# Causal attention: projections moved into the stream of heads, and fewer unread matrix multiplications

### Which function is being tuned?

```python
def _L1_attn_b_ref(x, Wq, Wk, Wv, Wo, bo):     # 16 heads of 8, sequence 512, batch 4, width 128
    b, s, _ = x.shape
    def to_heads(t):
        return t.reshape(b, s, H, HD).transpose(0, 2, 1, 3)
    Q = to_heads(x @ Wq)
    K = to_heads(x @ Wk)
    V = to_heads(x @ Wv)
    scale = 1.0 / jnp.sqrt(jnp.asarray(HD, x.dtype))
    scores = jnp.einsum('bhqd,bhkd->bhqk', Q, K) * scale
    causal_mask = jnp.triu(jnp.ones((s, s), dtype=bool), k=1)
    scores = jnp.where(causal_mask, jnp.asarray(-1000000.0, scores.dtype), scores)
    weights = jax.nn.softmax(scores, axis=-1)
    attn = jnp.einsum('bhqk,bhkd->bhqd', weights, V)
    attn = attn.reshape(b, s, D_OUT)
    return attn @ Wo + bo

# reference: x is (4, 512, 128); six layers come before this one, one after it
    x = x + _L1_attn_b_ref(_layernorm(x, axis=-1), ...)
```

### What was edited?

- Only four projections of 512 columns (queries and keys of the first two groups) run ahead of the stream. The other 28 become jobs of the ring: those of group i + 2 stand in the first two units of group i, one in each, between the two pairs of maxima on TensorE. ScalarE evicts one between its two exponentials of the unit, and VectorE completes it behind the third maximum.
- A projection's eviction and completion now have 512 columns, not 1,024.
- VectorE takes the values, rows and residual behind three maxima of a unit, not two; TensorE takes the values' projection behind the first two maxima.
- Of the eight unread full-array multiplications per group two are kept, before the third head's maximum in the first and the fourth set of maxima of a group (tiles 0 and 1).

```diff
         c_pt = WK[:, 0:6144].rearrange("p (c j s) -> p c j s", c=C_RING, j=4)
         c_va = WK[:, 6144:10240].rearrange("p (c t h n) -> p c t h n", c=2, t=T, h=H1)
         c_k = WK[:, 10240:14336].bitcast(F16).rearrange("p (c s) -> p c s", c=NG)
-        c_h = WK[:, 14336:15360].bitcast(F16).rearrange("p (c u s) -> p c u s", c=2, u=2)
+        c_h = WK[:, 14336:14848].bitcast(F16).rearrange("p (c s) -> p c s", c=2)
         c_qm = WK[:, 15360:15872].bitcast(F16).rearrange("p (c s) -> p c s", c=2)
...
+        def proj_unit(s):
+            i, half = divmod(s, T)
+            return 2 * (i + 2) + half if half < 2 and 0 <= i < NG - 2 else None
+
+        def between(s):
+            found = [(kind, n) for kind, n in (("v", v_unit(s)), ("proj", proj_unit(s)), ("row", row_unit(s)),
+                                               ("out", out_unit(s))) if n is not None]
+            assert len(found) < 2
+            return found
+
+
+
+        pe_jobs, dve_jobs = [], []
         for s in range(FIRST_UNIT, LAST_UNIT + 1):
-            for kind, n in (("v", v_unit(s)), ("max", s + C_AHEAD), ("row", row_unit(s)), ("out", out_unit(s)),
-                            ("max", s + C_AHEAD)):
-                if n is not None and (kind != "max" or n < CU):
-                    job_no.setdefault((kind, n), len(job_kind))
-                    job_kind += [(kind, n)] * (2 if kind == "max" else 1)
-        job_no["out", NB - 1] = len(job_kind)
-        job_kind += [("out", NB - 1)]
-
-        def job_index(kind, n, j=0):
-
-            first = job_no[kind, n]
-            return first + j + sum(k[0] != "max" for k in job_kind[first:first + 4] if j >= 2)
+            four = [("max", s + C_AHEAD, j) for j in range(4)] if s + C_AHEAD < CU else []
+            pe_jobs += four[:2] + between(s) + four[2:]
+            dve_jobs += four[:3] + between(s) + four[3:]
+        pe_jobs.append(("out", NB - 1))
+        dve_jobs.append(("out", NB - 1))
+
+        def ready_count(*job):
+
+            return sum(k[0] != "proj" for k in pe_jobs[:pe_jobs.index(job) + 1])
+
+        def read_count(*job):
+
+            return sum(k[0] not in ("proj", "out") for k in dve_jobs[:dve_jobs.index(job) + 1])
+
+        def job_bank(*job):
+
+            return JOB_BANKS[pe_jobs.index(job) % 3] if job not in FIRST_JOBS else FIRST_JOBS.index(job)
+
+        FIRST_JOBS = [("proj", i) for i in range(4)]
...
-            def bank_of(k):
-
-                if k >= 3:
-                    kind, n = job_kind[k - 3]
+            def bank_of(*job):
+
+                before = pe_jobs.index(job) - 3
+                if before >= 0:
+                    kind, n = pe_jobs[before][:2]
                     if kind == "out":
                         pe.wait_ge(x_done, at[p] + n + 1)
+                    elif kind == "proj":
+                        pe.wait_ge(c_parts_done, n + 1)
                     else:
-                        pe.wait_ge(c_job_read, sum(other[0] != "out" for other in job_kind[:k - 2]))
-                return JOB_BANKS[k % 3]
+                        pe.wait_ge(c_job_read, read_count(*pe_jobs[before]))
+                return job_bank(*job)
 
             def project(i):
-                w, G0 = (cq_w, ck_w)[i % 2], 2 * (i // 2)
-                if i >= 4:
-                    pe.wait_ge(c_parts_done, i - 3)
-                for u in range(2):
-                    g = (G0 + u) % GROUPS
-                    ins = nc.tensor.matmul(P[:, 2 * (i % 4) + u, :], w[:, 128 * g:128 * g + 128], xn[:, G0 // GROUPS, :],
-                                           start=True, stop=True)
-                ins.then_inc(c_proj_ready, 1)
+                G, w = i // 2, (cq_w, ck_w)[i % 2]
+                g = G % GROUPS
+                bank = bank_of("proj", i) if i >= 4 else job_bank("proj", i)
+                nc.tensor.matmul(P[:, bank, :], w[:, 128 * g:128 * g + 128], xn[:, G // GROUPS, :],
+                                 start=True, stop=True).then_inc(c_proj_ready, 1)
 
...
                 G, t = max_tile(m)
                 lo, w = 32 * j, 128 * (t + 1)
-                bank = bank_of(job_index("max", m, j))
-                if j % 2 == 0:
+                if j == 0 and m % T == 0:
+                    pe.wait_ge(c_parts_done, 2 * G + 2)
+                bank = bank_of("max", m, j)
+                if j == 2 and m % T in (0, 3):
                     nc.tensor.matmul(P[:, bank, :], c_k[:, G, 0:128], c_k[:, G, :], start=True, stop=True)
                 nc.tensor.matmul(P[:, bank, 0:w], c_q[lo:lo + 32, G, 128 * t:w], c_k[lo:lo + 32, G, 0:w],
                                  start=True, stop=True).then_inc(c_job_ready, 1)
...
-            for i in range(NG):
+            for i in range(4):
                 project(i)
-            pe.wait_ge(c_parts_done, NG)
             for s in range(FIRST_UNIT, LAST_UNIT + 1):
                 if 0 <= s < CU:
                     scores(s, 0)
-                if v_unit(s) is not None:
-                    project_values(v_unit(s))
                 if s + C_AHEAD < CU:
                     maxima(s + C_AHEAD, 0)
                     maxima(s + C_AHEAD, 1)
+                if v_unit(s) is not None:
+                    project_values(v_unit(s))
+                if proj_unit(s) is not None:
+                    project(proj_unit(s))
...
                     act.wait_ge(c_parts_done, i - 1)
+                bank = job_bank("proj", i)
                 if i % 2 == 0:
-                    ins = nc.scalar.activation(c_h[:, 0, :, :], P[:, proj_banks(i), :], ACT.Copy)
+                    ins = nc.scalar.activation(c_h[:, 0, :], P[:, bank, :], ACT.Copy)
                 else:
-                    ins = nc.scalar.activation(c_h[:, 1, :, :], P[:, proj_banks(i), :], ACT.Identity, bias=col("one_row"))
+                    ins = nc.scalar.activation(c_h[:, 1, :], P[:, bank, :], ACT.Identity, bias=col("one_row"))
                 ins.then_inc(c_high_done, 1)
...
             for G in range(NG):
                 b, g = G // GROUPS, G % GROUPS
                 for t in range(T):
                     exponent(G, t, 0)
+                    if proj_unit(T * G + t) is not None:
+                        high(proj_unit(T * G + t))
                     exponent(G, t, 1)
...
             def parts(i):
                 dve.wait_ge(c_high_done, i + 1)
-                G0 = 2 * (i // 2)
-                nc.vector.scalar_tensor_tensor(out=(c_q, c_k)[i % 2][:, G0:G0 + 2, :], in0=c_h[:, i % 2, :, :],
-                                               scalar=(LOW_Q, LOW_K)[i % 2], in1=P[:, proj_banks(i), :],
+                nc.vector.scalar_tensor_tensor(out=(c_q, c_k)[i % 2][:, i // 2, :], in0=c_h[:, i % 2, :],
+                                               scalar=(LOW_Q, LOW_K)[i % 2], in1=P[:, job_bank("proj", i), :],
                                                op0=ALU.mult, op1=ALU.add).then_inc(c_parts_done, 1)
 
             def take_values(b):
...
-            for i in range(NG):
+            for i in range(4):
                 parts(i)
             for s in range(FIRST_UNIT, LAST_UNIT + 1):
+                if s + C_AHEAD < CU:
+                    for j in range(3):
+                        maxima(s + C_AHEAD, j)
                 if v_unit(s) is not None:
                     take_values(v_unit(s))
-                if s + C_AHEAD < CU:
-                    maxima(s + C_AHEAD, 0)
-                    maxima(s + C_AHEAD, 1)
+                if proj_unit(s) is not None:
+                    parts(proj_unit(s))
                 if row_unit(s) is not None:
                     add_rows(row_unit(s))
                 if out_unit(s) is not None:
                     residual(out_unit(s))
                 if s + C_AHEAD < CU:
-                    maxima(s + C_AHEAD, 2)
                     maxima(s + C_AHEAD, 3)
             residual(NB - 1)
 
```

More of the change, by code:

```diff
@@ L1662, in st_banks @@
             return 2 * pair, 2 * pair + 1
-        def proj_banks(i):
-            return slice(2 * (i % 4), 2 * (i % 4) + 2)
         def max_tile(m):
@@ L1683, in row_unit @@
             return G + 1 if t == T - 1 and 0 <= G + 1 < NG else None
-        job_no, job_kind = {}, []
-        for s in range(FIRST_UNIT, LAST_UNIT + 1):
-            for kind, n in (("v", v_unit(s)), ("max", s + C_AHEAD), ("row", row_unit(s)), ("out", out_unit(s)),
-                            ("max", s + C_AHEAD)):
-                if n is not None and (kind != "max" or n < CU):
-                    job_no.setdefault((kind, n), len(job_kind))
-                    job_kind += [(kind, n)] * (2 if kind == "max" else 1)
-        job_no["out", NB - 1] = len(job_kind)
-        job_kind += [("out", NB - 1)]
-        def job_index(kind, n, j=0):
-            first = job_no[kind, n]
-            return first + j + sum(k[0] != "max" for k in job_kind[first:first + 4] if j >= 2)
+        def proj_unit(s):
[7 more added lines that the diff above has]
+        pe_jobs, dve_jobs = [], []
```

(75 more changed lines are left out.)

### What did one profiled run look like?

One profiled execution on the slowest core, in us unless ns is written; L12 is line 12 of the kernel. 1 busy time (PEld: TensorE's weight loads), 2 busy tenths in 40 slices (PEclk: granted clock), 3 DMA queues, 4 the chain that ended last, 5 costly groups with the idle time before them and its releaser, 6 DMA issues.

```text
span 1754.1 us, 26513 instructions
## 1 busy us (share of the span) xinstructions
PE 1326.5 (76%) x8624; PEld 655.8 (37%) x8624; DVE 1048.1 (60%) x1920; ACT 884.9 (50%) x1609; POOL 894.6 (51%) x734
## 2 busy tenths in 40 slices
PE   4666640996999999999852976770989999964396
PEld 1211120883223223232232864340875222213386
DVE  5899973674765766667172756453545676636153
ACT  6666630554665665656351543530764355543283
POOL 4777836561675766657424656016571122324474
PEclk8899865998999999999875987885999698986699
DMA  9999911229999900000022220001221011110223
GB/s 250 143 84 157 2 48 53 74 62 185 108 107 136 3 1 1 1 1 1 0 112 59 75 84 7 0 5 55 74 67 41 7 37 31 36 38 23 60 81 100
DMA packets 237533, 105.65 MB, mean 60 GB/s; under 512 B 107618, under 2 KB 229090, under 8 KB 236388
## 3 DMA queue, kind: packets, MB, share of 16 engines
q1 hardware_dynamic: 227428, 83.45, 36.4%
q0 software_dynamic: 9984, 20.60, 3.5%
HBM read 35.79 MB, written 68.21 MB: 59 GB/s over the span
## 4 chain that ended last, share of the span: by engine, by line
PE 60%; DVE 12%; POOL 11%; issue 9%; ACT 4%; DMA 3%; SPq 1%; POOLq 0%; ACTq 0%; DVEq 0%
PE P L480 13%; PE P L1255 7%; POOL s_slots L1047 5%; PE P L1239 5%; POOL WK L365 4%; PE P L1780 3%; PE P L896 3%; PE P L1214 2%; PE P L1242 2%; DVE WK L1910 2%; PE P L917 2%; PE P L895 2%; PE P L897 2%; PE P L1740 2%; PE P L1270 2%
## 5 line engine op out<-in xcount | busy, mean ns | idle before, releaser
L1053 POOL DMA_INDIRECT s_outs<-WK x184 | 215.4, 1170 | 148.1 <-ACT WK L969 112.0
L1390 POOL TENSOR_TENSOR WK<-WK 128x1024 f32<-128x1024 f32 x96 | 234.9, 2447 | 49.5 <-ACT WK L1340 49.1
L1430 DVE TENSOR_REDUCE y<-P 128x2 f16<-128x1024 f32 x128 | 157.3, 1229 | 121.9 <-PE P L1214 121.9
L1047 POOL DMA_INDIRECT s_slots<-WK x128 | 125.4, 980 | 113.2 <-DVE WK L788 76.6
L480 PE MATMUL P<-WK,w_hl 128*128 128x256 f16 (+1 forms) x1380 | 175.2, 282 | 3.2 <-issue 1.6
L1340 ACT ACTIVATE WK<-P 128x512 f32<-128x512 f32 x256 | 139.0, 595 | 61.3 <-PE P L1242 60.8
L365 POOL TENSOR_TENSOR WK<-WK 128x512 f32<-128x512 f32 x64 | 129.7, 2029 | 53.1 <-DVE WK L407 53.1
L852 PE MATMUL P<-ident_h,WK 128*128 128x128 f16 x368 | 38.2, 230 | 142.7 <-DMA WK<-s_slots 141.2
L480 PEld LDWEIGHTS P<-WK,w_hl 128*128 (+1 forms) x1380 | 133.9, 106 | 30.3 <-issue 12.1
L1910 DVE CUSTOM_DVE_ANT_0 WK<-P,WK 128x128 bf16<-128x128 f32 (+3 forms) x256 | 112.1, 488 | 52.9 <-PE P L1741 52.1
L1889 POOL TENSOR_SCALAR_AFFINE_SELECT WK<-WK 128x256 f32<-128x256 f32 x128 | 52.1, 408 | 178.0 <-ACT WK L1836 175.7
(11 more groups left out here) (265 smaller groups left out, 2894.2 us busy)
## 6 DMA issues: line engine op xcount, KB each, us to landing
s_slots<-blank SPq DMA_DIRECT2D x4, 10270.0 KB, 82.8
WK<-s_slots SPq DMA_DIRECT2D x92, 130.0 KB, 2.3
WK<-s_outs SPq DMA_DIRECT2D x32, 256.0 KB, 4.8
c_bounce<-raw SPq DMA_DIRECT2D x16, 256.0 KB, 2.0
s_outs<-WK POOLq DMA_INDIRECT x184
s_slots<-WK POOLq DMA_INDIRECT x128, 2.3
raw<-in_f_up SPq DMA_DIRECT2D x1, 2048.0 KB, 8.3
raw<-in_f_down SPq DMA_DIRECT2D x1, 2048.0 KB, 11.9
```

What stands on the lines that cost most here:

```text
L1047: nc.gpsimd.indirect_dma_start(s_slots[q], bass.IndirectOffsetOnAxis(ap=s_pos[:, t, i:i + 1], axis=0), rows_u[:, t, i, :], None).then_inc( ...
L1053: nc.gpsimd.indirect_dma_start(s_outs, bass.IndirectOffsetOnAxis(ap=blk_u[:, slot, t, TOK_SLOT:TOK_SLOT + 1], axis=0), s_o[:, ring, t, :], ...
L1390: nc.gpsimd.tensor_tensor(a_sum[:, g % 2, :, :], first, a_pt[:, m % PBUF, :, :], ALU.add)\
L1430: nc.vector.tensor_reduce(out=a_nm[:, g % 2, t, 0:65:64], in_=P[:, 0:2, :], op=ALU.max, axis=AX.X, negate=True).then_inc(a_max_done, 1)
```

### How fast was the old version?

| | |
|---|---|
| time, median of 3 runs | 1758.97 us (1755.56 to 1763.11) |
| profiled execution | 1755.85 us, its span 1754.1 us |
| mean granted clock of TensorE | 0.864 |
| TensorE busy (PE) | 1326.5 us, 76% |
| VectorE busy (DVE) | 1048.1 us, 60% |
| ScalarE busy (ACT) | 884.9 us, 50% |
| GpSimd busy (POOL) | 894.6 us, 51% |

### Did it help?

Run time went up by 5.2%.

The changed kernel took 1850.38 us (median of 4 runs, 1840.86 to 1852.87), the kernel before 1757.26 us beside it: a ratio of 1.0517, 95% interval 1.0462 to 1.0571. It is 5% slower, 93 us.

The account below looks back on a forecast made before the run. The prediction took TensorE, alone in front and 93 to 95% busy in the stream, as the bound: -25 us in front, +10 us of waits over 14 groups, other stream terms about cancelling, sum -15 us: 1744 us, range 1730 to 1765.

Parts of the forecast that it names:

- The front: Ahead of the stream in the causal stage: 28 projections leave, 24.2 us, and the last parts halve; about 25 us saved.
- The projections' return into the stream: In the stream, two per group: 1.73 us of TensorE, plus 0.7 us per group for slower bank turns and lost wait-filling work.
- The order on VectorE: In the stream: no cost given to job order; VectorE's work summed to 8.8 us per group, under 10.57.
- The six removed multiplications: In the stream, per group: six unread multiplications go, saving at most 1.92 us, about cancelling the projections' 1.73 us.
- The way to the other side: In the stream: clock stays at the lower 1.2 GHz, groups may grow 3 us or more, about 1790 us; slower: 0.14.

### Why was the prediction wrong?

The prediction was 1744 us, 15 us faster; the changed kernel took 1850.38 us, 93 us slower than before. The main cause is a part of the change that the prediction priced at nothing: on VectorE, the parts of a projection, the rows, the values and the residual stand behind the third maximum of a unit. In the kernel before, the rows and the residual stood behind the second, and the values ahead of the first. With these jobs moved back behind the second maximum, and nothing else changed, the kernel took 1780.70 us, 70 us less. The medians of all the combinations that ran:

| projections | unread per group | VectorE takes other jobs behind | us |
|---|---|---|---|
| in front (the kernel before) | 8 | second maximum (values: ahead of the first) | 1757.26 |
| in front | 2 | as in the kernel before | 1772.56 |
| in the stream | 8 | second maximum | 1750.95 |
| in the stream | 2 | second maximum | 1780.70 |
| in the stream | 8 | third maximum | 1832.35 |
| in the stream (the change) | 2 | third maximum | 1850.38 |

Beside the later runs the kernel before took 1756.12 and 1755.71 us.

**The front: right, a little less.** The prediction took 25 us off the front. Its parts ended at 1344.33 us in place of 1366.16, 21.8 us earlier. The missing 3 us are the clock: the eight passes left in front ran at 0.50 and took 6.75 us, where at the full clock eight of 0.433 us make 3.5.

**The projections' return into the stream: right in size, in part by luck.** It was priced at 1.73 us of TensorE and 0.7 us of waiting in the ring per group. With the projections in the stream, all eight unread multiplications kept and VectorE's other jobs behind the second maximum, a group takes 13.03 us at full clock (1417.67 to 1430.70), against 10.57 before: 2.46 us, where the two terms make 2.43. But the 0.7 us was put down without a sum, so its closeness is luck. Eviction and parts were a little longer than estimated, 0.70 and 0.75 us against 0.6 and 0.7. Over 14 groups 2.46 us make 34, more than the front gives. That this kernel was still not slower (1750.95 us, the kernel before 1755.71 us beside it) goes together with its clock, 1.00 from 1400 to 1550 us, where the kernel before fell to 0.83 on average from 1450 to 1500.

**The order on VectorE: missed, and the main cause.** The prediction summed each engine's work per group (8.8 us on VectorE, under a group's 10.57) and took it that VectorE would read a job when it was ready. But VectorE takes its jobs in program order. TensorE can't begin a job of the ring before the job three places ahead of it is read; the read of a projection stands behind a third maximum, which TensorE issues late in the unit, behind the projection, the four weighted sums of the values and two scores. So each engine waits for the other in turn: VectorE 2.48 us idle with the eviction done, then TensorE 1.32 us idle for the parts. The changed kernel lost 53.8 us of TensorE to waits for parts and rows, and with the order undone 11.4 us. With all eight unread multiplications kept, the same comparison is 1832.35 us in the new order and 1750.95 us in the old, 81 us. At the full clock a plain group of these two took 15.44 and 13.03 us, one with an output projection 17.30 and 14.08. So the order's price without any clock is 2.4 us in a plain group, about 34 us over the 14 groups with projections (an estimate), and somewhat more for those with an output projection. The rest, over half, goes with the clock, 0.75 over the stream against 0.93.

**The six removed multiplications: wrong in sign.** The prediction credited up to 1.92 us per group, measured as the distance to the next matmul, and then took part of it back because some of that work filled waits. With the projections in the stream and VectorE's other jobs behind the second maximum, groups at the full clock took 12.76 us without the six (1408.35 to 1421.11) and 13.03 us with them: 0.3 us. They had run where TensorE would otherwise have waited for VectorE: without them the maxima's matmuls wait 18.8 us for earlier maxima to be read, with them 3.3 us (2.8 + 0.5). And their removal costs clock, 0.73 over the stream against 0.93: 1780.70 us against 1750.95, 30 us slower. In the new order it cost 18 us (1850.38 against 1832.35), with the projections in front 16 us (1772.56 against the 1756.12 beside it).

**The way to the other side** was named, with 0.14 of the chances and 1790 us: the stream stays at half clock and groups grow by 3 us. The clock did stay there (0.50 for whole groups, 0.56 on average from 1345 to 1650 us), but a group grew by 9.6 us, to 20.2. Half clock and serial waits add up: when each engine waits for the other in turn, every slower matmul lies on the chain (a projection is 2.07 us of it, where it is 1.06 at full clock). Of the 9.6 us, 2.46 come with the projections, 2.4 with the order at the full clock (15.44 against 13.03 us), and the other 4.8 with half clock. With the projections in front and the same six multiplications gone, the stream ran at 0.58 and the time rose by only 16 us in all.

The Trainium skill, "TensorE: Matmul & The Clock Gate", section "A second HAM failure mode: psum-queue depth-cycling", tells of a kernel in which short idle times of TensorE, from cycling through PSUM banks, let its clock alternate between half and full. The traces here agree: TensorE's waits in the ring were short (at most 1.5 us for the parts and 1.0 us for the rows), and within single kernels both levels occur. Two pairs of kernels do the same work and differ in VectorE's order alone; with the waits the stream had 0.56 and 0.75, without most of them 0.73 and 0.93. The six unread multiplications count beside that: with the order and the projections' place unchanged, taking them out lowered the clock from 0.84 to 0.58, from 0.93 to 0.73 and from 0.75 to 0.56. Each of these clocks is of one profiled execution. Whether it is the idle time between the multiplications or their own work that counts stays open. Open too is how the cost of the new order divides between the parts, in the ring, and the rows, which the next scores wait for (14.9 us of waits): no run moved one alone.

### What carries over to other kernels?

When jobs are moved into a stream that shares a ring of buffers, write the orders of both engines side by side and follow one job round: producer, reader, and the producer's next use of the buffer. A sum of busy times, well under the period on every engine, says nothing about it; a reader whose job stands behind a later product of the waiting engine turns two overlapping engines into one chain. Before unread or other spare work is taken out, ask what the engine would do in that time, and whether its clock holds without it. Time such a removal by itself.

### What did the runs show of the hardware?

- TensorE's unread full-array multiplications, each 0.32 us apart from the next matmul, were worth 16 to 30 us of device time to keep: without six of eight per group the stream's mean granted clock fell from 0.84 to 0.58 (projections in front) and from 0.93 to 0.73 (in the stream, VectorE's other jobs behind the second maximum).
- The order in which VectorE reads the banks moved TensorE's clock: with the same work, 0.75 against 0.93 with eight unread multiplications, and 0.56 against 0.73 with two.
- Multiplications of the same 512 columns over 32 partitions didn't hold the clock in the one run made: 0.57, against 0.75 with the whole array.
- A lower clock doesn't always show in the time: with the projections in front and six unread multiplications gone, the kernel took only 16 us more, with its stream at 0.58 in place of 0.84.
